# Query and key projections of two attention blocks: one float32 product turned into three float32r products of parts, with new places in the schedule

## The diff under test

Three products of parts for queries and keys.

For images 2 to 15 in block 0 and 0 to 13 in block 1, ScalarE writes the normalized image a second time, as float32r (`xh_hi`), GpSimd subtracts that from `xh` (`xh_lo`), and each query or key piece is three float32r products of parts of weights and image, where it was one float32 product. The parts of the weights are made once, at the start. Values still take the float32 image. Places in the schedule move; in the opening, block 0's values of image 0 stand behind the first row maxima, one of them in the first round, and maxima before block 1 begins may use the two banks of `scores1`. Left out below are other tables' moved entries, semaphores, and waits that only guard buffers.

```diff
@@ -54,15 +54,16 @@
             ("max1", t, 0, None, None, first + 1),
-            ("exp1", t, 0, None, first + 1, None),
-            ("rinv", t, 0, None, None, first + 3),
+            ("exp1", t, 0, None, first + 2 - t % 2, None),
+            ("rinv", t, 0, None, None, first + 4 - t % 2),
             ("turn", t, 0, first + 3, first + 3, None),
...
 BLOCK1 = [(p[0], p[1], -1) + p[3:] for t in range(KT) for p in tile_pieces(t, TILE_FIRST + TILE_GAPS * t)] + [
-    ("out", 0, -1, GAPS + 13, None, GAPS + 13), ("out", 1, -1, GAPS + 42, None, GAPS + 43),
+    ("out", 0, -1, GAPS + 13, None, GAPS + 13),
+    ("out", 1, -1, GAPS + 42, None, GAPS + 43),
 ]
@@ -70,48 +71,80 @@
...
 NEXT0 = [
...
-    ("affine0", 0, 2, None, None, 61), ("norm0", 0, 2, None, GAPS + 1, None),
-    ("q0", 0, 2, GAPS + 5, GAPS + 5, GAPS + 5), ("q0", 1, 2, GAPS + 5, GAPS + 5, GAPS + 5),
-    ("k0", 0, 2, GAPS + 6, GAPS + 6, GAPS + 8), ("k0", 1, 2, GAPS + 7, GAPS + 7, GAPS + 8),
-    ("v0", 0, 2, GAPS + 11, GAPS + 11, None), ("v0", 1, 2, GAPS + 20, GAPS + 20, None),
...
+    ("affine0", 0, 2, None, None, 63),
+    ("norm0", 0, 2, None, GAPS + 0, None),
+    ("hi0", 0, 2, None, GAPS + 0, None),
+    ("q0", 0, 2, GAPS + 7, GAPS + 7, GAPS + 7),
+    ("q0", 1, 2, GAPS + 8, GAPS + 8, GAPS + 8),
+    ("k0", 0, 2, GAPS + 8, GAPS + 8, GAPS + 8),
+    ("k0", 1, 2, GAPS + 10, GAPS + 10, GAPS + 10),
+    ("v0", 0, 2, GAPS + 14, GAPS + 14, None),
+    ("v0", 1, 2, GAPS + 21, GAPS + 21, None),
 ]
 CHAIN = [
...
-    ("var1", 0, 0, GAPS + 23, None, GAPS + 24), ("affine1", 0, 0, None, None, GAPS + 27),
-    ("norm1", 0, 0, None, GAPS + 31, None), ("q1", 0, 0, GAPS + 36, GAPS + 36, GAPS + 37),
...
+    ("affine1", 0, 0, None, None, GAPS + 25),
+    ("norm1", 0, 0, None, GAPS + 28, None),
+    ("hi1", 0, 0, None, GAPS + 32, None),
+    ("q1", 0, 0, GAPS + 36, GAPS + 36, GAPS + 37),
...
 ADD_THEN = {
-    2: (("scale", 1, -1),), 4: (("form", 0, 0),), 6: (("rstd", 1, -1),), 20: (("rstd", 0, 2), ("scale", 0, 0),),
+    2: (("scale", 1, -1),),
+    5: (("rstd", 1, -1),),
+    6: (("form", 0, 0),),
+    9: (("low", 1, -1),),
+    21: (("rstd", 0, 2),),
+    22: (("scale", 0, 0),),
+    27: (("low", 0, 2),),
 }
+
+LAST_ADD_THEN = {4: (("scale", 1, -1),), 5: (("form", 0, 0),), 8: (("rstd", 1, -1),), 20: (("scale", 0, 0),)}
@@ -119,15 +152,15 @@
     ("q0", 0, 0, 1, 1, 1), ("k0", 0, 0, 2, 2, 2), ("mean0", 0, 1, 3, None, 3), ("k0", 1, 0, 4, 4, 4),
-    ("q0", 1, 0, 5, 5, 5), ("var0", 0, 1, 6, None, 6),
+    ("q0", 1, 0, 13, 13, 13), ("var0", 0, 1, 15, None, 16),
 ] + [("max", n, 0, 10 + n, None, 10 + n) for n in range(FIRST)] + [
-    ("v0", 0, 0, 18, 18, None), ("v0", 1, 0, 19, 19, None), ("affine0", 0, 1, None, None, 20),
-    ("gather", 0, 0, None, None, 10 + FIRST), ("shift", 0, 0, 11 + FIRST, None, 11 + FIRST)]
-HEAD_GAPS = 12 + FIRST
+    ("affine0", 0, 1, None, None, 22), ("gather", 0, 0, None, None, 10 + FIRST),
+    ("shift", 0, 0, 11 + FIRST, None, 11 + FIRST), ("v0", 0, 0, 12 + FIRST, 12 + FIRST, None)]
+HEAD_GAPS = 13 + FIRST
 FIRST_MAX = [*range(4), *(g for g in range(10, 24) for _ in range(2))]
...
 ROUND_FIRST = [p for p in ROUND if (p[0] not in ("max", "gather", "shift") or p[2]) and p[:3] != ("pv", 0, 0)] + [
-    ("pv_a", 0, 0, 5, None, None), ("pv_b", 0, 0, 11, None, None)] + [
+    ("pv_a", 0, 0, 5, None, None), ("pv_b", 0, 0, 11, None, None), ("v0", 1, 0, 1, 1, None)] + [
     ("max", FIRST + n, 0, g, None, g) for n, g in enumerate(FIRST_MAX)] + [
@@ -221,7 +254,7 @@
-    return head_maximum(piece) or (piece[2] == 0 and piece[0] in ("q0", "k0", "v0"))
+    return head_maximum(piece) or (piece[2] == 0 and piece[0] in ("q0", "k0"))
@@ -242,11 +275,11 @@
     uses, counts, last, free = {}, [[0, 0] for _ in range(BANKS)], [None] * BANKS, [(-1, 0)] * BANKS
-    for piece, _ in FIRST_PIECES + all_pieces(PE, images):
+    for piece, at in FIRST_PIECES + all_pieces(PE, images):
         if piece[0] in BANKED:
...
-            shared = (0, 1, 3, 4) if in_head(piece) else (0, 1)
+            shared = (0, 1, 3, 4) if in_head(piece) or (piece[0] == "max" and at < HEAD_GAPS + GAPS) else (0, 1)
             in_acc = piece[0] in IN_ACC and piece[1] == 0 and piece not in NOT_IN_ACC
@@ -303,17 +336,17 @@
         consts = sb("consts", [C, 3, C])
-        wq_scaled = sb("wq_scaled", [C, 2, C])
         bq_scaled = sb("bq_scaled", [C, 2])
         wp_scaled = sb("wp_scaled", [C, C])
-        wv_turned = sb("wv_turned", [C, C])
-        wv_proj = sb("wv_proj", [C, C])
         proj_bias = sb("proj_bias", [C, 2])
...
         xh = sb("xh", [C, N])
+
+        xh_hi, xh_lo = (sb(n, [C, N], F32R) for n in ("xh_hi", "xh_lo"))
+        w_hi, w_lo = (sb(n, [C, 4, C], F32R) for n in ("w_hi", "w_lo"))
         part = [sb(n, [C, N], F32R) for n in ("q_hi", "q_lo", "k_hi", "k_lo")]
@@ -436,6 +474,24 @@
+        def in_parts(b, i):
+
+            return i > 1 if b == 0 else i < images - 2
+
+        def parts_before(b, i):
+
+            return i - 2 if b == 0 else i
+
+        def parts_user_before(b, i):
+
+            if b == 0:
+                return ("k1", 1, i - 3) if i >= 3 else None
+            return ("k0", 1, i + 2)
+
+        def weight_of(n):
+
+            return w(n // 2, WQ) if n % 2 == 0 else w(n // 2, WK)
+
         def has0(i):
@@ -549,6 +607,15 @@
+            def low_norm(b, i):
+                before = parts_user_before(b, i)
+                if before:
+                    pool.wait_ge(bank_full[bank_of(before)], filled(before))
+                pool.wait_ge(norm_done[b], i + 1)
+                pool.wait_ge(xh_high_done[b], parts_before(b, i) + 1)
+                pool.tensor_tensor(xh_lo[:, :], xh[:, :], xh_hi[:, :].bitcast(F32),
+                                   ALU.subtract).then_inc(xh_low_done[b], 1)
+
             def add(i, half, kt, two):
@@ -566,16 +633,23 @@
             pool.wait_ge(prep_ve, PREP_VE)
+            for n in range(4):
+                pool.wait_ge(w_high_done, n + 1)
+                pool.tensor_tensor(w_lo[:, n, :], weight_of(n), w_hi[:, n, :].bitcast(F32),
+                                   ALU.subtract).then_inc(w_low_done, 1)
             for i in range(images):
...
                     add(i, half, kt, two)
-                    for piece, arg, offset in ADD_THEN.get(n, ()):
+                    for piece, arg, offset in (LAST_ADD_THEN if i == images - 1 else ADD_THEN).get(n, ()):
                         if has0(i + offset):
...
                                 scale(arg, i + offset)
+                            elif piece == "low":
+                                if in_parts(arg, i + offset):
+                                    low_norm(arg, i + offset)
                             else:
@@ -645,6 +719,15 @@
+            def high_norm(b, i):
+                before = parts_user_before(b, i)
+                if before:
+                    act.wait_ge(bank_full[bank_of(before)], filled(before))
+                act.wait_ge(affine_done[b], i + 1)
+                src = xin[:, :] if b == 0 else x1[:, i % 3, :]
+                act.activation(xh_hi[:, :], src, ACT.Identity, bias=gn[b][:, OFFSET:OFFSET + 1],
+                               scale=gn[b][:, GAIN:GAIN + 1]).then_inc(xh_high_done[b], 1)
+
             def high(b, which, half, i):
@@ -686,6 +769,9 @@
             act.activation(rowsum[:, 0:1], ones[:, 0:1], ACT.Exp)
+            act.wait_ge(prep_ve, 4)
+            for n in range(4):
+                act.copy(w_hi[:, n, :], weight_of(n)).then_inc(w_high_done, 1)
             act.wait_ge(prep_ve, PREP_VE)
@@ -827,18 +916,18 @@
             for b in range(2):
-                dve.tensor_scalar(wq_scaled[:, b, :], w(b, WQ), SCALE, None, ALU.mult).then_inc(prep_ve, 1)
+                dve.tensor_scalar(w(b, WQ), w(b, WQ), SCALE, None, ALU.mult).then_inc(prep_ve, 1)
                 dve.tensor_scalar(bq_scaled[:, b:b + 1], vec(b, BQ), SCALE, None, ALU.mult).then_inc(prep_ve, 1)
...
             dve.wait_ge(prep_pe, 3)
-            dve.tensor_copy(wv_turned[:, :], scores1[:, 0:C]).then_inc(prep_ve, 1)
+            dve.tensor_copy(mix[:, 0:C], scores1[:, 0:C]).then_inc(prep_ve, 1)
             dve.tensor_scalar(proj_bias[:, 0:1], acc[:, 0:1], vec(0, BP), math.sqrt(0.5), ALU.add,
...
             dve.wait_ge(prep_pe, 4)
-            dve.tensor_copy(wv_proj[:, :], scores1[:, HALF:HALF + C]).then_inc(prep_ve, 1)
+            dve.tensor_copy(w(1, WV), scores1[:, HALF:HALF + C]).then_inc(prep_ve, 1)
@@ -917,8 +1006,8 @@
-                        for n in range(FIRST):
-                            pe.wait_ge(bank_free[bank_of(("max", n, 0))][VE], given_back(("max", n, 0)))
+                        for b in (3, 4):
+                            pe.wait_ge(bank_free[b][VE], max(given_back(p) for p in uses if bank_of(p) == b))
                 T = KT * j + t
@@ -984,11 +1073,19 @@
                 elif name[0] in "qk":
-                    pe.wait_ge(norm_done[b], i + 1)
```

(82 more changed lines are left out.)

## The computation

```python
# block 0 (_L0_conv_ref), dh = 32
_x = _group_norm(x, gn_scale, gn_bias)                       # 32 groups
q = _lin_ch(_x, Wq, bq).reshape(B, HEADS, dh, H, W)          # k and v the same way
scores = jnp.einsum('bhdxy,bhdij->bhxyij', q, k) / sqrt(C)
weights = softmax(scores.reshape(B, HEADS, H, W, H * W), axis=-1).reshape(B, HEADS, H, W, H, W)
h = jnp.einsum('bhxyij,bhdij->bhdxy', weights, v).reshape(B, C, H, W)
ret = (x + _lin_ch(h, Wp, bp)) / sqrt(2.0)
# block 1 (_L1_conv_ref), N = 1024
h = _group_norm(x, gn_w, gn_b)                               # 8 groups
q, k, v = jnp.split(jnp.einsum('bnc,oc->bno', h_flat, qkv_w) + qkv_b, 3, axis=-1)
attn = softmax(jnp.einsum('bnc,bmc->bnm', q, k) * scale, axis=-1)
out = jnp.einsum('bnc,oc->bno', jnp.einsum('bnm,bmc->bnc', attn, v), proj_w) + proj_b
return out.transpose(0, 2, 1).reshape(B, C, H, W) + x
```

## The kernel as it stood

| what | value |
|---|---|
| median of 3 runs (lowest, highest) | 1652.08 us (1648.71, 1652.9) |
| profiled execution: its own time / its span | 1651.49 us / 1649.7 us |
| mean granted TensorE clock | 0.983 of full |
| busy: PE / DVE / ACT / POOL | 1603.9 / 1159.5 / 1066.2 / 1120.7 us |
| chain that ended last, share by engine | PE 88%, DVE 5%, ACT 3%, DMA 3% |
| first block 1 query projection of one image to that of the next, steady (813.76 to 910.8 us) | 97.0 us |
| TensorE waiting for VectorE's row maxima (L984 behind L770), 0 to 200 us | 7.0 us in 16 waits |
| the same, 200 to 1500 us | 0.5 us in 2 waits |
| TensorE clock granted, 20 to 80 us | 0.62 to 0.74 |

### One profiled run, no edit

How to read it: one execution, slowest core, us unless ns; L and a number is a source line. 1 busy time by engine, 2 the same in 40 slices (tenths; PEclk the granted TensorE clock), 3 DMA queues, 4 the chain that set the end, 5 groups by cost and what they waited for, 6 DMA issues and landing times.

```text
span 1649.7 us, 25701 instructions
## 1 busy us (share of the span) xinstructions
PE 1603.9 (97%) x9399; PEld 1073.1 (65%) x9399; DVE 1159.5 (70%) x1961; ACT 1066.2 (65%) x1826; POOL 1120.7 (68%) x531
## 2 busy tenths in 40 slices
PE   7898999999999999999999999999999999999998
PEld 5433566666666666667666666666766666665667
DVE  6676677777777677776777777677777777766242
ACT  1455666767667666767666676766667666665754
POOL 2488766886766777676687766678676668868710
PEclk8799999999999999999999999999999999999999
DMA  6504031140412214141130414114041411400000
GB/s 183 147 20 122 20 104 44 44 124 20 128 39 90 59 33 116 39 129 28 70 90 23 126 39 125 29 52 110 20 129 39 113 36 46 109 20 7 7 7 20
DMA packets 47660, 111.69 MB, mean 68 GB/s; under 512 B 5808, under 2 KB 6448, under 8 KB 47536
## 3 DMA queue, kind: packets, MB, share of 16 engines
q1 hardware_dynamic: 47248, 109.86, 24.0%
q10 hardware_dynamic: 288, 0.20, 0.0%
HBM read 67.84 MB, written 41.94 MB: 67 GB/s over the span
## 4 chain that ended last, share of the span: by engine, by line
PE 88%; DVE 5%; ACT 3%; DMA 3%; issue 1%; SPq 0%; POOL 0%; ACTq 0%; POOLq 0%
PE bank L984 14%; PE acc L909 14%; PE scores L952 14%; PE scores L891 13%; PE scores L939 7%; PE bank L993 3%; PE scores L931 3%; PE bank L989 3%; PE acc L989 3%; PE scores L932 3%; PE scores L933 3%; DVE halfmax L770 3%; PE bank L1011 2%; PE bank L1015 2%; DMA k_stack<-parts_dram 1%; ACT turned L621 1%
## 5 line engine op out<-in xcount | busy, mean ns | idle before, releaser
L560 POOL TENSOR_TENSOR sum<-sum,probs 128x1024 f32<-128x1024 f32 x444 | 1040.1, 2372 | 382.7 <-PE acc L909 374.2
L770 DVE TENSOR_REDUCE halfmax<-bank 128x1 f32<-128x512 f32 x1007 | 667.2, 685 | 236.1 <-PE bank L984 230.3
L601 ACT ACTIVATE probs<-scores 128x512 f32<-128x512 f32 x896 | 515.4, 599 | 190.7 <-PE scores L891 187.5
L891 PE MATMUL scores<-q_stack,k_stack 97*128 97x512 f32 x1024 | 447.9, 454 | 3.0 <-DMA q_stack<-neg 2.9
L984 PE MATMUL bank<-k_stack,q_stack 96*128 96x512 f32 x992 | 424.1, 446 | 18.1 <-DVE halfmax L770 7.5
L984 PEld LDWEIGHTS bank<-k_stack,q_stack 96*128 96x128 f32 x992 | 187.8, 192 | 140.0 <-DVE halfmax L770 76.3
L952 PEld LDWEIGHTS scores<-v,turned 128*128 128x128 f32 x1952 | 251.1, 192 | 36.6 <-ACT turned L621 17.7
L952 PE MATMUL scores<-v,turned 128*128 128x128 f32 x1952 | 258.1, 276 | 4.3 <-ACT turned L621 3.8
L891 PEld LDWEIGHTS scores<-q_stack,k_stack 97*128 97x128 f32 x1024 | 194.8, 192 | 100.1 <-issue 78.8
L614 ACT ACTIVATE probs<-scores,negmax 128x1024 f32<-128x1024 f32 x128 | 142.7, 1114 | 153.2 <-DVE negmax L809 153.2
L909 PE MATMUL acc<-probs,v 128*32 128x512 f32 x1792 | 223.5, 611 | 0.0
(11 more groups left out here) (109 smaller groups left out, 1382.8 us busy)
## 6 DMA issues: line engine op xcount, KB each, us to landing
q_stack<-parts_dram SPq DMA_DIRECT2D x96, 256.0 KB, 5.2
k_stack<-parts_dram SPq DMA_DIRECT2D x96, 256.0 KB, 7.2
xin<-x_dram SPq DMA_DIRECT2D x16, 512.0 KB, 3.5
x<-x_dram SPq DMA_DIRECT2D x16, 512.0 KB, 3.5
parts_dram<-q_hi SPq DMA_DIRECT2D x16, 512.0 KB, 2.6
parts_dram<-q_lo SPq DMA_DIRECT2D x16, 512.0 KB, 3.1
parts_dram<-k_hi SPq DMA_DIRECT2D x16, 512.0 KB, 3.7
parts_dram<-k_lo SPq DMA_DIRECT2D x16, 512.0 KB, 4.1
```

What stands on the lines that cost most here:

```text
L560: pool.tensor_tensor(total, total, probs[:, ring_slot(i, half, kt), 2 * two:2 * two + 2, :], ALU.add).then_inc(added[two], 1)
L601: act.activation(dst, score_bank(i, index), ACT.Exp).then_inc(exp_done, 1)
L770: dve.tensor_reduce(halfmax[:, h, t, half:half + 1], banks[p][:, :], AX.X, ALU.max).then_inc(bank_free[p][VE], 1)
L891: pe.matmul(score_bank(i, index), ks[0:SPLIT + 1, i % 2, h, tile(kt)], qs[0:SPLIT + 1, q_half(i, half), h, :], start=True, stop=True).then ...
```

## Expected

TensorE, busy 99.57 us between 900 and 1000 us, was taken as the bound: 1652 - 17 (shorter pieces) - 3 (opening) + 2 (waits) = 1634 us, range 1626 to 1645; faster by over 0.3% given 0.88.

## On the chip

Run time went down by 0.78%.

The changed kernel takes 1639.49 us (median of 5 runs, 1634.54 to 1643.33) against 1652.08 us (5 runs, 1648.46 to 1652.9). The ratio is 0.9922, with a 95% interval of 0.9898 to 0.9946: faster by 12.6 us.

A forecast was written before the change was run, and what follows sets the result against it.

The forecast's parts named there:

- The saving per piece: Query and key pieces on TensorE: three float32r products replace two 0.86 us passes, saving 0.155 us; 112 pieces, 17 us.
- The allowance for waits: TensorE waiting for the projection's new steps, 3.5 us of 6 in block 1 plus queueing: 2 us over the kernel.
- The strongest way to the other side: GpSimd's subtraction ending 1 us behind TensorE's turn in both blocks: 28 waits eat 28 us against 20 gained, 1660 us.
- The two new steps: 28 second normalizations on ScalarE, about 1.1 us each, and 28 subtractions on GpSimd, about 2.4 us each.
- The opening: Lent banks shorten row-maximum waits, 7.0 us before 200 us; VectorE bounds part, so 2 to 4 us, summed as 3.
- moving the values: In the opening, taking the values out of the first row of maxima: taken as worth nothing.

## Looking back

### Why the prediction was right, and which of its steps missed

Forecast were 1634 us in 1626 to 1645, faster; measured were 1639.5 us, a ratio of 0.9922. The main cause of the measured gain is that three float32r products are shorter than one float32 product where TensorE is the bound. With every piece put back to float32 and all else left, the kernel took 1651.8 us, 0.9997 of the kernel before: the parts are worth 12 us, the rest of the change nets to nothing. Both versions ran at the same median granted clock, 0.987.

**The saving per piece (0.155 us, 112 pieces, 17 us) was right.** The products ran 0.235 us apart. A round has 8 such pieces and took 97.0 us before; once the wait named in the next paragraph was removed by a further edit, it took 95.7 us, and 97.0 - 8 x 0.155 = 95.76 us. With the wait in place 12 of the 17 us were left. The Trainium skill, "FP8 and Floating Point Precision", section "TensorE Precision Notes", says that true FP32 takes four passes through the array; by that rule a float32 product would be 4 x 0.235 = 0.94 us, an estimate, and the traces have 0.86, which decides.

**The allowance for waits (2 us, put down to GpSimd coming late) was the step that missed.** In the rounds GpSimd was never late: its subtraction ended 3.8 us ahead of the first product in block 0 and 2.3 us in block 1. What TensorE waited for was a PSUM bank, which no term of the sum has. Block 0's first query piece and first key piece share one, and the key piece may write only after ScalarE (0.69 us) and VectorE (0.75 us) have read the query. The change put them one gap apart and made the products between them shorter, so TensorE stood still 0.79 us in each round. With float32 products at the same places the wait was 0.47 us. In all, TensorE's listed waits for a low part and for the keys' DMA, 210 to 1460 us, rose from 4.2 to 12.6 us: 8.4 us where 2 were allowed. Moving that key piece one gap later, past four other products, brought 1628.2 us, a ratio of 0.9853 (0.982 to 0.9885), and a round of 95.7 us where the changed kernel has 96.2, with no wait left at that place. That shows it; 9.4 us of what it won lie in the twelve steady rounds, the rest in the opening, where the two executions also differed in the granted clock. The Trainium skill, "PSUM — Partial Sum Buffer", section "PSUM bank collisions raise a hardware error", has the rule behind the wait: a bank isn't arbitrated between engines, so a semaphore must keep the writer out while it is read. The trace agrees: ScalarE's read, VectorE's read and the next product follow one another, 807.12, 807.85 and 808.65 us.

**The strongest way to the other side (GpSimd's subtraction 1 us late in both blocks, 1660 us) did not come about.** It has a place where it starts, though: with the first query piece put a gap earlier TensorE waited for the subtraction once, 2.49 us in the opening, and in the changed kernel the first product of parts, at 135.85 us, starts only 0.15 us behind the end of its subtraction. The two new steps took 1.23 and 2.39 us where the prediction has 1.1 and 2.4, which changed nothing.

**The opening (3 us from lent banks, nothing from moving the values) was mis-sized, in the other direction.** Up to the second output projection of image 1 the profiled executions took 252.7 us before and 246.2 us after, 6.5 us less, where the prediction has 3 us and its 12 pieces would make 1.9. With the banks of `scores1` no longer lent to the row maxima of the opening, the kernel took 1646.4 us, some 7 us more, and its opening 5.3 us more at no lower a granted clock, so lending is worth about twice what I gave it. With the values back in the first maxima's row it took 1637.7 us, no difference, as forecast: the first score came 3.8 us later and nothing of that was left 107 us on. The 1.9 us are not to be seen: with float32 pieces the opening took 244.9 us. And the clock is in the 6.5 us: its mean over the opening was 0.90 before and 0.92 after, and 2% of 250 us would be 5 us, an estimate at most, since TensorE also waits there. The runs do not part the two.

**The keys' DMA was in no term.** Block 0's last key piece moved from gap 7 to gap 10, the first row maximum that needs it through DRAM only from gap 19 to gap 20. Waits for it in the rounds went from 2.0 to 4.2 us. Putting the first two maxima a gap later took these waits away and cost more: 1645.3 us, every round about 97.1 us.

So the 5.5 us between 1634 and 1639.5 are the waits, 6.4 us more than allowed, less 1.6 us by which the opening came out shorter than its terms; that these went opposite ways is luck, and so is the clock's part in the second. The end (behind image 13) took 230.7 us, 229.5 before, though 4 pieces in it should have saved 0.6. With float32 pieces it took 232.7 us: the parts did save there, and the moved places cost 3.2 us; why is open.

### What to carry to other kernels

When products on the bounding engine get shorter, list what stands between a bank's filling and its next filling, and add up the readers (here 0.69 + 0.75 us and the hand-overs, 2.5 us from first product to free) against the work in between, now at its new length. Where it falls short, move the second user behind independent work: one gap was worth 9.4 us in the steady rounds (11 us measured in all), and moving the first user forward instead only handed the wait to the next piece in the reader's order. Check the slack of DMA round trips that start behind a moved piece, and time a move against the idle time of the other in-order engines, since a piece taken from such a place can cost more than the wait that it cures. Before the parts of two profiles are compared, compare their granted clocks stretch by stretch: two executions with the same order of work differed by 2.3 us within 70 us.

### What was not expected of the hardware

GpSimd's subtraction of 128x1024 with a float32r result took 2393 ns, as long as its float32 addition (2381 ns), and VectorE's row maxima did not slow with GpSimd busier by 67 us (685 ns before, 680 after). A wait shows smaller in the list of waits than it is from start to start: 0.65 us listed, 0.79 us lost. And a long wait of TensorE was paid twice: behind one of 2.49 us (with the first query piece a gap earlier) the granted clock was 0.50 from 138 to 142 us, where the changed kernel had 1.00, and that version's opening became 4.4 us longer; behind one of 1.56 us in the kernel before it was 0.58 from 543 to 547 us, and the round took 3.4 us more. Over the rounds of the changed kernel, with waits of 0.35 to 1.12 us, it was 1.00.
